# A graph layer whose message rows in device memory go from 528 to 576 bytes

## The chip, the cores and the metric

The kernel runs on one core of a Trainium2 chip. The metric is the device time of one execution in microseconds (us); lower is better. Three executions of the kernel before took 1601.38, 1608.49 and 1611.1 us, median 1608.49 us.

## The reference

A graph has 6250 nodes with 128 features each and 106250 directed edges, sorted by `dst`. Each edge has 128 features of its own. Cut to what matters:

```
h   = softplus(edge_attr @ W1 + b1) - log(2)      # 106250 x 128
w   = h @ W2 + b2                                 # 106250 x 128
msg = x[dst] * w                                  # 106250 x 128
agg = segment_sum(msg, src, 6250)                 # add each message to row src
out = layernorm(x + agg, eps=1e-5)                # 6250 x 128
```

All is float32. The edges are sorted by the node that is read (`dst`), not by the node that is summed into (`src`), so messages have to be moved between the two orders.

## The kernel before, in words

The 106250 edges are cut into 208 groups of 512 (`GROUP`), four tiles of 128. The groups make five chunks (`CHUNKS` = 52, 52, 52, 36, 16 groups). The nodes make 49 blocks of 128.

For each group g the engines do this. SyncE (SP) issues the loads: 512 rows of edge features (L471), 128 rows of `x` from the lowest `dst` of the group on (`window_x`, L491), and the group's `dst` numbers (`id_rows`, L481). TensorE (PE) transposes the edge features (L1180), multiplies by W1 (L1188), gathers `x[dst]` by multiplying a one-hot matrix with the window split in three bf16 parts (L1201), and multiplies by W2 (L1210, L1215). ScalarE (ACT) and VectorE (DVE) do the softplus and the evictions; DVE makes the messages (`msg`, L997), ACT writes beside each message the place of its node in its block (L722). GpSimd (POOL) then scatters the group with four indirect DMAs (L639), each of which writes 128 rows of `msg` to computed rows of the tensor `messages` in device memory. A buffer of `msg` (four of them, `DEPTH`) may be written again once its scatter has landed (semaphores `scattered`).

A row of `messages` has `WIDTH` float32 numbers: 128 of the message, one with the node's place in its block, and padding. `WIDTH` was 132: rows of 528 bytes. `messages` is sorted by block of nodes: each block has room for a whole number of 128-row tiles in each chunk (6, 5, 4, 3 or 2 of them). Two chunks' worth of room is used in turn, and the last chunk has its own.

Room that the scatter may leave unwritten must hold zeros. Before the first chunk POOL issues eight DMAs that fill part of `messages` with zeros (L603); in steps 4 to 31 SP issues 28 more for the second chunk, one in each step (L541). Each of them moves runs of 12 rows (`FILL_ROWS`), read from the tile `zeros`, of which only the first 1 to 32 partitions are used:

```
place[:, r0:r1, :].rearrange("b (m r) w -> b m (r w)", r=FILL_ROWS),
zeros[0:n, :].unsqueeze(1).broadcast_to(
    [n, (r1 - r0) // FILL_ROWS, FILL_ROWS * WIDTH])
```

The runs start at rows whose number is a multiple of 4. The eight DMAs of POOL are issued before anything else of the loop: the loads of the first groups on SP's queue run beside them. The scatter of chunk c waits for the fill of its room (`prefilled`).

A chunk behind, the messages are summed. An item is one to three blocks of one chunk: at most six tiles. `load_region` (L500) on SP reads an item's rows, for each partition the k rows that follow each other, with k the tiles of a block:

```
return messages[block_row(c, b):block_row(c, b + n), :].rearrange(
    "(b p k) w -> p b (k w)", b=n, p=P)
```

DVE turns the places into a one-hot matrix (`hot`, L1008), PE multiplies it with the messages (`ps_y`, L1245), which reads the first 128 numbers of each row, and DVE adds the result to `y_sb` (L1022). Four region buffers are in turn. There are 214 such loads. Items of the fourth chunk (c = 3) are summed from group 200 on and beyond; those of the last chunk stand behind the loop, with the layernorm.

The order of work on each engine is written out in the program: in step s each engine does its part for groups s, s-1, s-2 or s-3, and the items of the step.

Of the kernel before, what the change touches and what calls it, by code (L numbers as in the profile page):

```python
# [9 lines left out]
P = 128  # L10
# [7 lines left out]
SPLITS = 3  # L18
BLOCKS = 49
KINDS = BLOCKS + 1  # L20
WIDTH = P + 4
CHUNKS = (52, 52, 52, 36, 16)

# [12 lines left out]
def gnn_program(nc, x, src, dst, edge, w1, b1, w2, b2, out):  # L37
# [60 lines left out]
    def rows_of(c):  # L98
        return sum(cap(c, b) for b in range(KINDS))
# [4 lines left out]
    def chunk_row(c):  # L104
        return c % BUFFERS * buffer_rows
# [18 lines left out]
    with ctx:  # L124
        def sb(name, shape, dtype):
            return ctx.enter_context(nc.sbuf_tensor(name, shape, dtype))
# [9 lines left out]

        messages = nc.dram_tensor("messages", (sorted_rows, WIDTH), fp32, kind="Internal").ap()
        dst_ids = nc.dram_tensor("dst_ids", (groups, GROUP), u8, kind="Internal").ap()
# [15 lines left out]
        kind_row = sb("kind_row", [P, KINDS], bf16)  # L154
        zeros = sb("zeros", [P, FILL_ROWS * WIDTH], fp32)
        w1_sb = sb("w1_sb", [P, P], fp32)
# [52 lines left out]
        x_dst = sb("x_dst", [P, 2, GROUP], fp32)  # L209
        msg = sb("msg", [P, DEPTH, TILES, WIDTH], fp32)  # L210

        region = sb("region", [P, REGIONS, ITEM_TILES, WIDTH], fp32)
        hot = sb("hot", [P, HOTS, ITEM_TILES, P], fp32)
# [161 lines left out]
        def fills(c, rows_at_once):  # L375

            found = []
            for (low, high), same in groupby(range(BLOCKS), lambda b: (least(c, b), cap(c, b))):
                same = list(same)
                for b in same[::ENGINES]:  # L380
# [4 lines left out]
                    for r0 in range(low, high, step):  # L385
# [3 lines left out]
                            zeros[0:n, :].unsqueeze(1).broadcast_to(  # L389
                                [n, (r1 - r0) // FILL_ROWS, FILL_ROWS * WIDTH])))  # L390
            r0, r1 = chunk_row(c) + rows_of(c), chunk_row(c) + buffer_rows
            if r1 > r0:
                r = (r1 - r0) // 32
                assert r <= FILL_ROWS
                found.append((messages[r0:r1, :].rearrange("(p r) w -> p (r w)", p=32),
                              zeros[0:32, 0:r * WIDTH]))
            return found
# [961 lines left out]
```

## Time and profile before

| | us |
|---|---|
| three executions | 1601.38, 1608.49, 1611.1 |
| their median | 1608.49 |
| the profiled execution | 1602.42 |
| its span, first to last instruction | 1600.5 |
| PE busy in the span | 1104.1 |
| DVE, POOL and ACT busy | 907.8, 901.3, 691.3 |
| bytes moved by DMA | 234.10 MB, 146 GB/s over the span |
| mean granted TensorE clock | 0.86 |

The profile is that of one execution. Its own time, 1602.42 us, is 1.9 us more than its span, for what lies around the instructions. Busy time is that of instructions; the DMA share is the mean busy share of the 16 DMA engines that move the data. A wait is put down to what ended it ("remote" or "another core or an unknown queue" where the profile found no event that did; there is one core here). "issue" is time in which an engine waited for nothing that the profile shows.

### The profile page before, as it was taken

The page shows a single profiled execution, that of the slowest core. Times are in us where ns is not written, and L with a number is a line of the kernel's source. Part 1 is how long each engine was busy: PE and PEld are TensorE (multiplying, and loading weights), DVE is VectorE, ACT ScalarE, POOL GpSimd, SP SyncE. Part 2 cuts the span into 40 slices and gives each one's busy share as a digit, 9 for nine tenths or more (in the row PEclk, how much of TensorE's full clock was granted, in tenths as well). Part 3 has the DMA queues.
Part 4 walks back from the last instruction along what each step waited for, and adds up shares of the span by engine and source line. Part 5 has one row for each costly group of instructions (what it writes and reads, how often), then busy time and mean ns, then how long its engine had stood idle before and what let it go on. Part 6 is the DMA issues. An engine that isn't in the chain of part 4 may idle for free.

```text
span 1600.5 us, 24875 instructions
## 1 busy us (share of the span) xinstructions
PE 1104.1 (69%) x7916; PEld 890.5 (56%) x7916; DVE 907.8 (57%) x2043; ACT 691.3 (43%) x1319; POOL 901.3 (56%) x856
## 2 busy tenths in 40 slices
PE   0135666665577887787768878768688988767663
PEld 0023445444456676666546766657466777557663
DVE  7235445464364676574446766655466775456556
ACT  0024445444453454454445544444454444453124
POOL 2017666656576776656666766656566766654400
PEclk9768887788887898988888988979889999789998
DMA  9748685433354555454345655544256656356554
GB/s 118 75 85 191 160 171 126 109 104 103 93 162 140 154 168 161 150 155 145 112 137 159 186 161 163 154 124 148 92 168 198 210 174 186 105 152 188 162 158 144
DMA packets 163887, 234.10 MB, mean 146 GB/s; under 512 B 28179, under 2 KB 94648, under 8 KB 163755
## 3 DMA queue, kind: packets, MB, share of 16 engines
q1 hardware_dynamic: 135547, 169.48, 39.7%
q0 software_dynamic: 28208, 63.01, 14.1%
q8 instruction: 65, 1.06, 0.3%
q14 instruction: 67, 0.55, 0.1%
HBM read 159.37 MB, written 73.01 MB: 145 GB/s over the span
## 4 chain that ended last, share of the span: by engine, by line
PE 32%; another core or an unknown queue 22%; issue 15%; ACT 10%; DVE 8%; DMA 6%; SPq 6%; POOL 1%; DVEq 0%; ACTq 0%; POOLq 0%
PE ps_y L1245 10%; PE ps_w L1215 6%; PE ps_x L1201 5%; PE ps_h L1188 5%; ACT softlog L701 3%; PE ps_t L1180 3%; ACT softlog L704 3%; DMA dst_ids<-id_out 3%; DMA region<-messages 2%; DVE hot L1008 2%; ACT x_dst L712 2%; PE ps_w L1210 1%; DVE y_sb L1022 1%; SPq L471 1%
## 5 line engine op out<-in xcount | busy, mean ns | idle before, releaser
L639 POOL DMA_INDIRECT messages<-msg,row_idx x832 | 892.3, 1072 | 612.2 <-DVE msg L997 382.9
L1245 PEld LDWEIGHTS ps_y<-region,hot 128*128 128x128 f32 x2024 | 266.8, 206 | 157.2 <-DVE y_sb L1022 81.8
L1245 PE MATMUL ps_y<-region,hot 128*128 128x128 f32 x2024 | 279.5, 292 | 73.5 <-DVE y_sb L1022 50.0
L692 ACT ACTIVATE edge_t<-ps_t 128x512 f32<-128x512 f32 x208 | 123.7, 595 | 441.0 <-remote 247.7
L997 DVE TENSOR_TENSOR msg<-ps_w,x_dst 128x512 f32<-128x512 f32 x208 | 142.6, 686 | 289.9 <-remote 228.2
L1215 PE MATMUL ps_w<-w_sb,soft 128*128 128x128 f32 x1664 | 268.4, 302 | 41.7 <-issue 40.1
L1215 PEld LDWEIGHTS ps_w<-w_sb,soft 128*128 128x128 f32 x1664 | 255.0, 215 | 66.3 <-issue 59.0
L712 ACT ACTIVATE x_dst<-ps_x 128x512 f32<-128x512 f32 x208 | 122.4, 588 | 326.0 <-remote 253.7
L1201 PE MATMUL ps_x<-window_x,onehot 128*128 128x128 bf16 x832 | 171.4, 234 | 121.7 <-ACT x_dst L712 66.4
L1188 PE MATMUL ps_h<-edge_t,w_sb 128*128 128x512 f32 x416 | 250.7, 686 | 4.5 <-issue 4.1
L1180 PE MATMUL ps_t<-ident,edge_sb 128*128 128x128 f32 x832 | 152.6, 308 | 144.8 <-DMA edge_sb<-in_edge_attr 69.7
L987 DVE SCALAR_TENSOR_TENSOR soft<-ps_h,b_neg,softlog 128x512 f32<-128x512 f32 x208 | 154.8, 744 | 125.7 <-ACT softlog L706 80.6
L1180 PEld LDWEIGHTS ps_t<-ident,edge_sb 128*128 128x128 f32 x832 | 113.2, 160 | 160.7 <-issue 88.4
L1201 PEld LDWEIGHTS ps_x<-window_x,onehot 128*128 128x128 bf16 x832 | 98.1, 118 | 186.8 <-issue 179.2
L1008 DVE TENSOR_TENSOR hot<-lane_row,region 128x640 f32<-128x640 f32 (+2 forms) x214 | 173.6, 826 | 48.6 <-DMA region<-messages 46.1
L1201 PE MATMUL ps_x<-window_low,onehot 128*128 128x128 bf16 x832 | 170.9, 231 | 13.3 <-issue 13.2
L1201 PE MATMUL ps_x<-window_rest,onehot 128*128 128x128 bf16 x832 | 171.8, 235 | 11.4 <-issue 10.9
L701 ACT ACTIVATE softlog<-ps_h,b_col 128x512 f32<-128x512 f32 x208 | 142.9, 687 | 56.5 <-PE ps_h L1188 23.0
L706 ACT ACTIVATE softlog<-softlog,one 128x512 f32<-128x512 f32 x208 | 150.3, 722 | 6.8
L704 ACT ACTIVATE softlog<-softlog 128x512 f32<-128x512 f32 x208 | 131.2, 631 | 6.6
L1022 DVE TENSOR_TENSOR y_sb<-ps_y,y_sb 128x128 f32<-128x128 f32 (+3 forms) x132 | 47.7, 362 | 124.3 <-remote 113.2
L980 DVE TENSOR_SCALAR onehot<-id_rows,lane 128x512 bf16<-128x512 uint8 x208 | 102.0, 490 | 22.3 <-DMA id_rows<-dst_ids 19.9
(118 smaller groups left out, 932.5 us busy)
## 6 DMA issues: line engine op xcount, KB each, us to landing
edge_sb<-in_edge_attr SPq DMA_DIRECT2D x208, 256.0 KB
region<-messages SPq DMA_DIRECT2D x116, 330.0 KB
region<-messages SPq DMA_DIRECT2D x57, 396.0 KB
window_x<-in_x SPq DMA_DIRECT2D x208, 64.0 KB
id_rows<-dst_ids SPq DMA_DIRECT2D x208, 64.0 KB
messages<-msg,row_idx POOLq DMA_INDIRECT x832
region<-messages SPq DMA_DIRECT2D x40, 264.0 KB
messages<-zeros POOLq DMA_DIRECT2D x2, 2079.0 KB, 53.2
```

The source lines that it names most:

```text
L639: pool.indirect_dma_start(out=messages, out_offset=bass.IndirectOffsetOnAxis(ap=row_idx[:, j:j + 1], axis=0), in_=msg[:, b, q, :], in_offs ...
L701: nc.scalar.activation(part, ps_h[g % 2][:, :], ACT.Abs, bias=b1_col[:, 0:1]).then_inc(abs_done, 1)
L704: nc.scalar.activation(part, part, ACT.Exp, scale=-1.0).then_inc(exp_done, 1)
L706: nc.scalar.activation(part, part, ACT.Ln, bias=one[:, 0:1]).then_inc(log_ready, 1)
L712: nc.scalar.activation(x_dst[:, g % 2, :], ps_x[:, :], ACT.Copy).then_inc(x_dst_ready, 1)
L987: nc.vector.scalar_tensor_tensor(soft[:, g % 2, :], ps_h[g % 2][:, :], b1_neg[:, 0:1], softlog[:, g % 2, :], ALU.max, ALU.add).then_inc(so ...
L1008: nc.vector.tensor_tensor(hot[:, i % HOTS, 0:n * k, :], lanes, region[:, i % REGIONS, 0:n * k, P:P + 1].broadcast_to([P, n * k, P]), ALU.i ...
L1180: last = nc.tensor.transpose(ps_t[:, q * P:(q + 1) * P], edge_sb[:, b, q, :], ident[:, :])
L1188: nc.tensor.matmul(ps_h[g % 2][:, :], w1_sb[:, :], edge_t[:, g % 2, :], start=True, stop=True).then_inc(h_ready, 1)
L1201: last = nc.tensor.matmul(ps_x[:, q * P:(q + 1) * P], onehot[:, g % 2, q::TILES], part, start=(k == 0), stop=(k == SPLITS - 1))
L1215: last = nc.tensor.matmul(ps_w[g % 2][:, q * P:(q + 1) * P], soft[:, g % 2, q * P:(q + 1) * P], w2_sb[:, :], start=False, stop=True, skip_ ...
L1245: last = nc.tensor.matmul(into[:, a * feat:(a + 1) * feat], hot[:, i % HOTS, a * tiles + k, :], region[:, i % REGIONS, a * tiles + k, 0:feat],
```

## The change

One constant changes:

```diff
-WIDTH = P + 4
+WIDTH = P + 16
```

A row of `messages`, and with it of the tiles `msg` and `region`, takes 144 float32 numbers, 576 bytes, in place of 132, 528 bytes. 576 is nine times 64; 528 is eight times 64 and 16. So each row starts and ends on a multiple of 64 bytes, where before only each fourth row started on one. The 48 bytes that are added to a row are padding. No instruction, wait or order changes on PE, DVE, ACT or SP; sizes of transfers do. POOL's row of instructions at the start of the program, before (-) and after (+):

```order
@@ -6,12 +6,12 @@
 L597 UNCONDITIONAL_BRANCH
 L599 MEMSET repeated_ids 1x246
-L600 MEMSET zeros 128x1584
-L603 DMA messages<-zeros 11x21x1584
-L603 DMA messages<-zeros 24x1x1584
-L603 DMA messages<-zeros 32x1x1584
-L603 DMA messages<-zeros 16x21x1584 x2
-L603 DMA messages<-zeros 3x21x1584
-L603 DMA messages<-zeros 28x1x1584
-L603 DMA messages<-zeros 32x528
+L600 MEMSET zeros 128x1728
+L603 DMA messages<-zeros 11x21x1728
+L603 DMA messages<-zeros 24x1x1728
+L603 DMA messages<-zeros 32x1x1728
+L603 DMA messages<-zeros 16x21x1728 x2
+L603 DMA messages<-zeros 3x21x1728
+L603 DMA messages<-zeros 28x1x1728
+L603 DMA messages<-zeros 32x576
```

Nothing moves: the same eight fills stand in the same places, and each run of 12 rows has 1728 numbers (6912 bytes) in place of 1584 (6336 bytes). The first number is that of partitions of `zeros` read, the second how often.

## Rows read from the trace of the kernel before

**Rows 1.** Page, engines: busy us (share of the span) xinstructions; DMA in 40 slices; HBM.
```profile
span 1600.5 us, 24875 instructions
PE 1104.1 (69%) x7916; PEld 890.5 (56%) x7916; DVE 907.8 (57%) x2043; ACT 691.3 (43%) x1319; POOL 901.3 (56%) x856
DMA  9748685433354555454345655544256656356554
HBM read 159.37 MB, written 73.01 MB: 145 GB/s over the span
```

**Rows 2.** Waits over the span: us in total, times, longest us.
```profile
POOL messages L639 <- DVE msg L997: 382.9, 96, 99.7
ACT x_dst L712 <- remote: 253.7, 67, 9.4
DVE msg L997 <- remote: 228.2, 61, 8.8
DVE hot L1008 <- DMA region<-messages: 46.1, 32, 5.1
```

**Rows 3.** Timeline of 0 to 115 us: start us, us, engine, instruction, idle before it.
```profile
1.06 1.41 POOL L600 MEMSET zeros<- 128x1584 f32 x1
2.79 4.87 POOL L603 DMA_DIRECT2D messages<-zeros  x8 [0.31 <-POOL zeros L600]
53.98 8.71 SPq L471 DMA_DIRECT2D edge_sb<-in_edge_attr  x1
102.00 1.12 PE L1180 MATMUL ps_t<-ident,edge_sb 128*128 128x128 f32 x4 [48.69 <-DMA edge_sb<-in_edge_attr]
106.12 0.43 SPq L471 DMA_DIRECT2D edge_sb<-in_edge_attr  x1
109.80 1.11 POOL L639 DMA_INDIRECT messages<-msg,row_idx  x1 [99.68 <-DVE msg L997]
```

**Rows 4.** DMA of 0 to 105 us: queue's packets, MB, share; issues, KB, us to landing.
```profile
q0 software_dynamic: 1584, 6.72, 65.3%
...
messages<-zeros POOLq DMA_DIRECT2D x1, 66.0 KB, 97.1
```

**Rows 5.** Stretches: engines' busy us (x instructions), TensorE clock, DMA share, GB/s.
```profile
0.00:35.00 35.00, 1.62 (x6) 1.25 (x6) 26.15 (x70) 1.91 (x2) 9.02 (x24) 1.00 0.94 119
35.00:70.00 35.00, 4.66 (x16) 2.65 (x16) 14.06 (x52) 3.23 (x5) 0.00 (x0) 0.81 0.90 90
70.00:105.00 35.00, 3.00 (x10) 1.78 (x11) 4.41 (x9) 0.73 (x2) 0.00 (x0) 0.50 0.36 53
```

**Rows 6.** DMA queues of 285 to 450 us, then of 450 to 1440 us.
```profile
q1 hardware_dynamic: 11124, 10.10, 23.7%
q0 software_dynamic: 3347, 7.09, 12.2%
...
q1 hardware_dynamic: 85324, 112.42, 40.2%
q0 software_dynamic: 18751, 39.63, 11.1%
```

**Rows 7.** Stretches, L639 alone: us, busy us (x scatters), clock, DMA share, GB/s.
```profile
105.00:285.00 180.00, 114.43 (x106) 0.83 0.71 157
285.00:450.00 165.00, 98.77 (x102) 0.81 0.36 105
```

**Rows 8.** Page: most frequent region load, count and KB; the chain by engine.
```profile
region<-messages SPq DMA_DIRECT2D x116, 330.0 KB
PE 32%; another core or an unknown queue 22%; issue 15%; ACT 10%; DVE 8%; DMA 6%; SPq 6%; POOL 1%; DVEq 0%; ACTq 0%; POOLq 0%
```

**Rows 9.** Waits of 1440 to 1600 us; then pieces of the chain there.
```profile
DVE hot L1008 <- DMA region<-messages: 41.1, 27, 5.1
...
1510.81 4.93 DMA region<-messages
```

## The prediction

> **What bounds the kernel now.** I read the page's engine rows first, then the waits, then the trace in stretches, because the change touches only transfers. No engine is full: PE is busy in 69% of the span, and the DMA engines are mostly at 3 to 6 tenths, with 9 and 7 in the first two slices [rows 1]. So bytes that are added cost time only where something waits for a transfer. The waits say where that is. PE waits 48.7 us for edge features in one wait, at the start [rows 3]. DVE waits 46.1 us for regions, of which 41.1 us lie in 1440 to 1600 us [rows 2, 9]. In between the long waits are those of ACT and DVE with no known end (253.7 and 228.2 us), and POOL's for messages [rows 2]; POOL's includes 99.7 us at the start. The reader is to see three stages: a start of some 105 us that hangs on transfers, a loop of some 1400 us in which engines wait for each other, and an end in which regions are read faster than in the loop.
>
> **The start.** POOL issues the eight zero fills from 2.79 us on [rows 3]. The last one, 66.0 KB, is issued at the end of that row, near 7.1 us, and lands 97.1 us later, at 104.2 us [rows 3, 4]. Until then SP's own issues take up to 8.7 us each, against 0.43 us for the same load at 106.12 us, and the edge features that PE wants land only at 102.0 us [rows 3]. The first scatter starts at 109.80 us, after a message and not after a fill: POOL's wait ends with DVE's `msg` [rows 3]. So the fill holds the loads of the first groups, and through them everything. In these 105 us the fill's queue moved 6.72 MB in 65.3% of 16 engines, 0.653 x 16 x 105 = 1097 engine-us, that is 6.1 GB/s an engine; the same queue with the scatter moves 39.63 MB in 0.111 x 16 x 990 = 1758 engine-us, 22.5 GB/s an engine, later [rows 4, 6]. The fill is slow by its form: its source is a few partitions. Each run of it had 6336 = 99 x 64 bytes and started at a multiple of four rows, 2112 = 33 x 64 bytes, so it was on multiples of 64 before and can gain nothing there. Each run grows by 576/528 = 1.0909, the same runs in the same order. If the whole stretch of 104.2 - 2.8 = 101.4 us is paced by bytes, it grows by 9.2 us. The lower bound is 0, if packets or the way of issuing pace it: the last 35 us moved only 53 GB/s at a share of 0.36, where the first 35 us moved 119 GB/s [rows 5]. I take 8 us, since the queue's slow bytes are the same throughout and a thin tail fits fills that read three partitions.
>
> The memset of `zeros`, 1.41 us, for which the first fill waits, grows in proportion too: 0.1 us [rows 3]. The memset of the padding of `msg` writes 15 numbers for 3 per tile; POOL is idle for 99.68 us behind it, which hides it; without that cover it would be some tenths of a us [rows 3].
>
> **The loop.** The scatter's and the region's bytes grow by 9.09%. What does one of them cost an engine? From 285 to 450 us there are no regions and no fills: q1 carries edge features, windows and numbers, pieces that start on large powers of two, 10.10 MB in 0.237 x 16 x 165 = 626 engine-us: 16.1 GB/s. q0 carries the 528-byte rows of the scatter alone: 7.09 MB in 322 engine-us: 22.0 GB/s [rows 6]. Rows that are off the 64-byte multiples are moved faster per byte than aligned ones. From 450 to 1440 us q1 has regions beside the rest: 145 groups' worth of loads (10.10 MB / 26 = 0.388 MB each, so 56.3 MB at 16.1 GB/s, 3500 engine-us) leave 56.1 MB of regions in 6368 - 3500 = 2870 engine-us, 19.5 GB/s [rows 6]. I see no price on misaligned rows to win back, so the added bytes cost as bytes: the scatter is 11.1 points of share and the regions 2870/15840 = 18.1 points, and 9.09% of 29.2 is 2.7 points more, on 52.
>
> How much of that reaches the step? Compare 105 to 285 us (second fill running, share 0.71) with 285 to 450 us (share 0.36): 106 scatters in 180 us against 102 in 165 us, four a group, so 6.79 and 6.47 us a group [rows 7]. With 35 points more share the step is 0.32 us longer, and part of it is the start of the pipeline. 2.7 points give at most 0.32 x 2.7/35 = 0.025 us, 5 us over 208 groups. The lower bound is 0: no wait of the loop ends with a region or an edge load but some 5 us of DVE's [rows 2, 9]. I take 1.5 us, nearer 0, since a doubled share hardly moved the step. What hides the rest are the waits of the engines for each other. POOL's own time per scatter goes by descriptors, of which there are as many as before.
>
> Here the Trainium skill has a rule that speaks against the change: "DMA: Bandwidth & Descriptors", section "How a descriptor splits into AXI transactions". A descriptor is cut at multiples of 256 bytes, in beats of 32 bytes, and what lies between the 256-byte boundary below its start and the start is fetched for nothing. By it a row of 528 bytes takes 17 to 24 beats, 20.5 in the mean, a row of 576 bytes 18, 20, 22 or 24, mean 21: the scatter costs 2.4% more and not 9.1%, a region of five rows (86.5 to 93 beats) 7.5%, a run of the fill (201 to 216) 7.5%. 64 bytes is not the boundary that counts there. The estimate by that page is 7.5% of 101 us at the start and about two thirds of the rest, some 10 us instead of the 11 below. The rows cannot tell the two apart.
>
> **The end.** Most regions are 330 KB [rows 8] and become 360 KB; the others grow by the same part. In 1440 to 1600 us DVE waits 41.1 us for them, in 27 waits, and pieces of up to 5 us stand on the chain that ends last [rows 9]. If all of it is bytes: 3.7 us. If it is latency: 0. I take 1.5 us.
>
> **Sum.** 8 + 0.1 + 1.5 + 1.5 = 11.1 us. Against the profiled execution's own 1602.4 us that is 1613.5 us. The median of the runs shown lies 6.1 us above that execution, within their spread of 10 us; put on the median, 1608.5 + 11.1 = 1619.6 us, 0.7% slower.
>
> **The rivals.**
> *The fill is not paced by bytes.* For it: the thin last 35 us [rows 5]. Against it: 6.1 GB/s an engine while 94% of the engines' time is taken [rows 4, 5]. Then 3.1 us remain: 1611.6 us.
> *The loop feels the bytes.* The chain has 22% in waits with no known end and 6% in DMA [rows 8]. If the 22% (352 us) hang on transfers, and grow as the share does, 2.7/52 = 5.2%, that is 18 us in place of 1.5: 1636 us. For it: scatter buffers and window loads are waited for by just ACT and DVE. Against: the step at share 0.71 and at 0.36 [rows 7].
> *Aligned rows are cheaper (faster).* A write of 528 bytes begins or ends inside a 64-byte piece of memory; if such a piece costs a read and a write, completions of scatters come late, `msg` buffers come free late, and the 22% are that wait. If a tenth of the 352 us went, it is -35 us in the loop beside +9.6 elsewhere: 1583 us. It decides once it takes over 10 us off, and it needs the scatter's share to fall below 11.1% in spite of its bytes. For it: only that the trace doesn't name what ends those waits. Against: 22 GB/s an engine for misaligned rows, the best rate of any stretch [rows 6], and written bytes are 73.01 MB, about what the program writes, and read ones 159.37 MB [rows 1]. That the rows of the tensor don't start at a multiple of 64, because its base doesn't, falls in with "nothing gained": the bytes cost the same.
>
> **How the numbers follow.** Forecast (1613 to 1626 us) 0.57; fill not byte-paced 0.17; loop feels it 0.18; cheaper rows 0.08. The range leaves out the faster rival and what lies beyond the slow one: 1601 to 1637 us. About 1% is what a measurement tells from no change; that is 1592.4 and 1624.6 us. Faster by over 1%: 0.07. Slower: most of the loop rival and the upper end of the forecast, 0.25. Within: 0.68.
>
> **What would show it.** The 72.0 KB fill landing near 106 to 113 us after its issue, where it was 97.1; PE's first transposes after the long wait at 109 to 111 us, the first scatter near 118. The fill queue at 7.3 MB in 0 to 115 us. q0 at near 12% and 43.2 MB for the same groups in the loop, and 6.5 us a group. HBM read 166.0 and written 79.3 MB. DVE's waits for regions at the end 41 to 45 us. Wrong: a scatter share under 11%, or a loop whose step differs by over 0.1 us (20 us in all), or a start that doesn't move.

## The result and the profile after

Rows of 576 bytes take 1614.8 us (median of 16 runs) against 1603.24 us of the kernel before (16 runs): a ratio of 1.0068, 95% interval 1.0045 to 1.0091, so +10.9 us by the ratio. The forecast had +11.1 us. A second measurement (6 runs, below) gave more, 1.0154 with 1.0096 to 1.0212. The two differ by more than their intervals allow (0.0086, where the two intervals together allow 0.0062). Weighted by their intervals they give 1.0080, which is 13 us; it is used below as "pooled", but the true ratio may lie anywhere between the two. The sign and the order of the size are plain; that it is 11 us and not 14 or more is not.

The profiled execution of after took 1629.0 us, 14 us above the median of its runs, so its span isn't to be held against the one of before. What can be held against it are single stages. The page of after: first the span, then DMA and HBM:

```profile
span 1626.9 us, 24875 instructions
...
DMA packets 163887, 247.11 MB, mean 152 GB/s; under 512 B 28179, under 2 KB 94648, under 8 KB 163755
...
HBM read 166.03 MB, written 79.35 MB: 151 GB/s over the span
```

The bytes are those forecast (166.0 and 79.3 MB), in as many instructions as before. Where they cost time is seen at the start. The timeline of after, as [rows 3]:

```profile
1.06 1.53 POOL L600 MEMSET zeros<- 128x1728 f32 x1
2.90 4.86 POOL L603 DMA_DIRECT2D messages<-zeros  x8 [0.31 <-POOL zeros L600]
105.47 1.12 PE L1180 MATMUL ps_t<-ident,edge_sb 128*128 128x128 f32 x4 [52.02 <-DMA edge_sb<-in_edge_attr]
113.86 1.05 POOL L639 DMA_INDIRECT messages<-msg,row_idx  x1 [103.47 <-DVE msg L997]
```

And the DMA of its first 115 us, as [rows 4]: the fill's queue, and the last fill with the us to its landing:

```profile
q0 software_dynamic: 1584, 7.33, 66.2%
messages<-zeros POOLq DMA_DIRECT2D x1, 72.0 KB, 105.1
```

The last fill lands 105.1 us after its issue, where it took 97.1 us: 8.0 us more, 8.2% for 9.1% more bytes. PE's wait for edge features ends at 105.47 and not at 102.00 us, the first scatter starts at 113.86 and not at 109.80 us: 3.5 and 4.1 us later.

More of the 8 us comes in the groups behind, for SP's queue is held up until the fill is nearly through. SP's first quick issue behind the fill is the load of a window; in before, then in after:

```profile
105.23 0.38 SPq L491 DMA_DIRECT2D window_x<-in_x  x1
```

```profile
111.30 0.38 SPq L491 DMA_DIRECT2D window_x<-in_x  x1
```

It comes 6.1 us later. L639 alone, from 0 us to the moment at which 160 scatters (40 groups) have started: in before, then in after:

```profile
0.00:376.00 376.00, 166.86 (x160) 0.80 0.63 125
```

```profile
0.00:383.00 383.00, 162.64 (x160) 0.87 0.66 128
```

So after is 7 us behind by group 40, though the clock granted to TensorE was the higher one there (0.87 against 0.80). This figure is good to some 4 us only: in two profiles of one kernel with 560 bytes (below) the 161st scatter starts at 380.6 and 385.2 us. Two stretches of after behind the fill, L639 alone, without regions and with the second fill, as [rows 7] but 10 us later:

```profile
115.00:295.00 180.00, 109.51 (x105) 0.81 0.74 162
295.00:460.00 165.00, 98.22 (x102) 0.82 0.37 111
```

In the second, 102 scatters in 165 us are 6.47 us a group, as in before. The count is of whole scatters, and one more or less is 0.06 us a group. In the loop proper, DMA queues of 450 to 1440 us in after, as [rows 6]:

```profile
q1 hardware_dynamic: 84192, 115.35, 40.2%
q0 software_dynamic: 18646, 43.01, 11.7%
```

The scatter's share goes from 11.1% to 11.7%, that of the queue with the regions stays at 40.2%. At the end DVE waits 44.6 us for regions, where it was 41.1 us [rows 9]; waits of after, 1467 to 1627 us:

```profile
DVE hot L1008 <- DMA region<-messages: 44.6, 30, 5.3
```

### The profile page after: what moved, and what is told of

It is laid out like the page before. It is cut to its first block, busy times and chain, and to the rows that moved or that the text cites. A ratio compares the mean times of both kernels' runs of the same rounds, so it can differ in the third digit from the quotient of the medians.

```text
span 1626.9 us, 24875 instructions
## 1 busy us (share of the span) xinstructions
PE 1120.3 (69%) x7916; PEld 903.3 (56%) x7916; DVE 909.9 (56%) x2043; ACT 693.1 (43%) x1319; POOL 889.9 (55%) x856
## 2 busy tenths in 40 slices
DMA packets 163887, 247.11 MB, mean 152 GB/s; under 512 B 28179, under 2 KB 94648, under 8 KB 163755
## 4 chain that ended last, share of the span: by engine, by line
PE 35%; another core or an unknown queue 18%; issue 16%; DVE 9%; ACT 8%; DMA 6%; SPq 6%; DVEq 1%; POOL 1%; ACTq 0%; POOLq 0%
PE ps_y L1245 12%; PE ps_w L1215 7%; PE ps_x L1201 6%; PE ps_h L1188 6%; PE ps_t L1180 3%; ACT softlog L701 3%; ACT softlog L704 3%; DMA dst_ids<-id_out 2%; DMA region<-messages 2%; DVE hot L1008 2%; ACT x_dst L712 2%; PE ps_w L1210 2%; SPq L448 1%; DVE y_sb L1022 1%
## 5 line engine op out<-in xcount | busy, mean ns | idle before, releaser
L639 POOL DMA_INDIRECT messages<-msg,row_idx x832 | 880.6, 1058 | 650.5 <-DVE msg L997 405.1
L1245 PEld LDWEIGHTS ps_y<-region,hot 128*128 128x128 f32 x2024 | 278.1, 213 | 173.6 <-issue 101.0
L1245 PE MATMUL ps_y<-region,hot 128*128 128x128 f32 x2024 | 294.1, 301 | 81.4 <-DVE y_sb L1022 43.1
L1201 PE MATMUL ps_x<-window_x,onehot 128*128 128x128 bf16 x832 | 175.9, 238 | 105.3 <-ACT x_dst L712 71.9
L1201 PE MATMUL ps_x<-window_low,onehot 128*128 128x128 bf16 x832 | 175.2, 235 | 12.0 <-issue 11.8
L1201 PE MATMUL ps_x<-window_rest,onehot 128*128 128x128 bf16 x832 | 175.7, 238 | 10.7 <-issue 10.6
## 6 DMA issues: line engine op xcount, KB each, us to landing
messages<-zeros POOLq DMA_DIRECT2D x2, 2268.0 KB, 60.7
```

The source lines that it names most:

```text
L639: pool.indirect_dma_start(out=messages, out_offset=bass.IndirectOffsetOnAxis(ap=row_idx[:, j:j + 1], axis=0), in_=msg[:, b, q, :], in_offs ...
L1201: last = nc.tensor.matmul(ps_x[:, q * P:(q + 1) * P], onehot[:, g % 2, q::TILES], part, start=(k == 0), stop=(k == SPLITS - 1))
L1245: last = nc.tensor.matmul(into[:, a * feat:(a + 1) * feat], hot[:, i % HOTS, a * tiles + k, :], region[:, i % REGIONS, a * tiles + k, 0:feat],
```

## The experiments

Three theories. **S**: the change costs time at the start, since the zero fill is paced by its bytes, and little elsewhere. **L**: the loop pays for the bytes of the scatter and the regions. **A**: rows that begin off the multiples of 64 bytes have a price, which 576 saves and which hides a part of what the bytes cost. Ratios are to the kernel before on the same chip, with their 95% interval.

### The fill alone made larger

Rows stay 528 bytes. In `fills`, for the first chunk:

```diff
-lambda b: (least(c, b), cap(c, b))
+lambda b: (least(c, b) - (0 if c else 24), cap(c, b))
```

> Rows stay 528 bytes. Only the zero fill ahead of the first chunk is made larger, by 24 rows in each of the 49 blocks (about 9.3% more fill bytes, as much as the change adds to it); the scatter and the regions are as before. Theory S (the change costs its time at the start, because the fill is paced by bytes): 7 to 9 us slower than before, fill landing 8 to 9 us later. Theory L (the loop pays for the bytes): 0 to 1 us. Theory A (aligned rows win something back that hides a larger price of bytes): says nothing here but that the fill's price is its own.

Measured: 1.0044 (1.0011 to 1.0077), +7 us, for 9.2% more bytes of the first fill. The DMA of its first 115 us, then its first scatter, and its scatters up to 383 us:

```profile
q0 software_dynamic: 1728, 7.34, 64.5%
...
messages<-zeros POOLq DMA_DIRECT2D x1, 66.0 KB, 105.3
```

```profile
114.17 1.06 POOL L639 DMA_INDIRECT messages<-msg,row_idx  x1 [104.02 <-DVE msg L997]
```

```profile
0.00:383.00 383.00, 169.84 (x160) 0.85 0.63 124
```

The fill's queue moved what it moves in after (7.34 against 7.33 MB), the last fill landed at 105.3 against 105.1 us, the first scatter started within 0.3 us of it, and 160 scatters were under way by 383 us as there. SP's first quick window load comes at 112.21 us (111.30 in after). With rows of 528 bytes in scatter and regions this kernel has the start of after. The two fills have the same bytes in a different number of packets, 1728 here and 1584 in after, and land together: it is the bytes that count and not the packets. S holds for the start, and the price of the fill alone is told apart from no change.

### Other widths with the slow fill

`WIDTH = P + 12` (560 bytes), the change itself again, and `WIDTH = P + 20` (592 bytes). Rows of 624 bytes (`P + 28`), which were to show the price at twice the change, gave no time: their tiles do not fit into SBUF.

> Rows of 560 bytes: 6.1% more bytes than 528, but like 528 not a multiple of 64 (8 x 64 + 48), so only each fourth row starts on one. Theory S, all is bytes: two thirds of what 576 cost, +7 us, ratio about 1.0045. Theory A, rows of 576 gain by their alignment: 560 has bytes without the gain and is at least as slow as 576, +11 us or more.

> Rows of 560 bytes again, since the first result (1.008) was above that of 576 bytes though its bytes are fewer. Theory S (bytes alone): +7 us, ratio 1.0045, below that of 576 in the same job. Theory A (a start off the multiples of 64 has a price that 576 saves): again as slow as 576 or slower.

> The change itself again, beside 560 and 624 on the same chip. Both theories: ratio near 1.0068.

> Rows of 592 bytes, 12.1% more than 528, 9.25 x 64, so off the multiples of 64 like 528 and 560. Theory S, bytes alone: the fill 12 us later in its landing, the time 4/3 of what 576 costs (0.8% pooled over both measurements), ratio 1.010 to 1.011. Theory A, a price on misaligned rows of the size by which 560 lies above its share (0.3%, 5 us): 1.014 or more.

| bytes a row | multiple of 64 | last fill lands, us | first scatter, us | ratio |
|---|---|---|---|---|
| 528 | no | 97.1 | 109.80 | 1 |
| 560 | no | 101.6, 102.5 | 112.6, 111.4 | 1.008 (1.0048 to 1.0112), 1.0086 (1.0053 to 1.0119) |
| 576 | yes | 105.1, 105.4 | 113.9, 114.2 | 1.0068 (1.0045 to 1.0091), 1.0154 (1.0096 to 1.0212) |
| 592 | no | 107.5 | 117.1 | 1.0133 (1.0084 to 1.0182) |

The landing goes by the bytes: +4.5 to 5.4, +8.0 to 8.3 and +10.4 us for 6.1, 9.1 and 12.1% more, 0.74 to 0.91 us for each per cent, with no step at the aligned width. SP's first quick window load shows the same at 109.1, 109.1 (560), 111.3, 111.9 (576) and 114.6 us (592), against 105.2. The ratios are less tidy. 560 lies above the 1.0045 that S expected of it, twice, by some 6 us; 592 lies above 1.010 by less than its interval, and below the 1.014 that A asked for, but its interval holds both. The excess of 560 is what A would say. Against A stands the one direct pair: on the same chip 560 gave 1.0086 and 576 gave 1.0154, so 560 was the faster of the two, where A had it as slow or slower. The intervals overlap a little. These kernels alone do not settle A.

The scatter's rate can be looked at by itself. The DMA queue of the scatter in 450 to 1440 us with rows of 560 bytes (first run), then of 576 (second run):

```profile
q0 software_dynamic: 18666, 41.84, 11.6%
```

```profile
q0 software_dynamic: 18624, 42.95, 11.6%
```

At 16 engines and 990 us these are 22.8 and 23.4 GB/s an engine, where 528 had 22.5 [rows 6]. So 9.1% more bytes cost the scatter 5 to 6% more of the engines' time, and rows of 576 bytes are moved some 3% faster per byte than rows of 560. It is a gain on half a point of DMA share. That it is one of alignment is not shown, for 640 bytes, also a multiple of 64, has no such gain over 592. The same queue and stretch with 592 and with 640 bytes, both with the spread fill of the next section:

```profile
q0 software_dynamic: 27609, 43.61, 12.4%
```

```profile
q0 software_dynamic: 27264, 46.57, 13.1%
```

These are 22.2 and 22.4 GB/s an engine, where 528 bytes with that fill had 22.7. By an estimate from the count of beats in the Trainium skill, "DMA: Bandwidth & Descriptors", section "How a descriptor splits into AXI transactions", a row would cost the engines 4.9% more with 560 bytes, 2.4% with 576 and 7.3% with 640. The measured 5% for 560 agrees with it; the 5 to 6% for 576 and the 23% for 640 (21% more bytes) do not. The scatter writes these rows, and by its words the page tells of reads.

### The fill from many partitions

The same rows of zeros in as many DMAs, but in runs of 3 rows, read from 84 to 128 partitions of `zeros` in place of 1 to 32. Cut to what matters; the last fill, of 66.0 KB, is spread over 128 partitions too:

```diff
-FILL_ROWS = 12
+FILL_ROWS = 3
...
-place[:, r0:r1, :].rearrange("b (m r) w -> b m (r w)", r=FILL_ROWS),
-zeros[0:n, :].unsqueeze(1).broadcast_to(
-    [n, (r1 - r0) // FILL_ROWS, FILL_ROWS * WIDTH])))
+m = (r1 - r0) // FILL_ROWS
+place[:, r0:r1, :].rearrange("b (m r) w -> m b (r w)", r=FILL_ROWS),
+zeros[0:m, :].unsqueeze(1).broadcast_to([m, n, FILL_ROWS * WIDTH])))
```

> Rows of 528 bytes, the same fill but in runs of 3 rows that are read from 84 to 128 partitions of the zero tile, in place of runs of 12 rows from 1 to 32 partitions. If the fill was slow by the few partitions it read (theory S), it ends within 20 to 40 us in place of 104, the first scatter starts 35 to 55 us earlier (VectorE's own work of the start, 45 us, then bounds it), and the kernel takes about 1560 us, ratio 0.965 to 0.98. If the fill is paced by its writes into device memory, nothing moves by over 5 us.

> As the kernel with the spread fill, with rows of 576 bytes. Theory S: the start no longer hangs on the fill's bytes, so 576 costs against 528 only the loop's and the end's terms, 1.5 + 1.5 us, +3 us, at most 9. Theory L: the full difference of the change stays, +11 us.

> The spread fill with rows of 560 bytes, off the multiples of 64; the start does not hang on bytes there. Theory S: between 528 (0.972) and 576 (0.973), so 0.972 to 0.973. Theory A (misalignment priced in the loop): above 576, 0.976 or more.

> The spread fill with rows of 592 bytes, off the multiples of 64, between 576 (0.973) and 640 (0.977), both aligned. Theory S: on the line between them, 0.974. Theory A: above both, 0.979 or more.

> The kernel with the spread fill (528 bytes: 1556 us, 576 bytes: 1555 us) with rows of 640 bytes, 21% more bytes in the scatter and in the regions. Theory S with loop and end terms near nothing: 1555 to 1563 us, ratio to the kernel before 0.972 to 0.977. Theory L: the loop's and the end's terms of the forecast, 3 us at 9%, give +7 us; at their upper bounds, 9 us, +20 us, ratio about 0.985.

| bytes a row | multiple of 64 | first scatter, us | ratio |
|---|---|---|---|
| 528 | no | 60.7 | 0.972 (0.9669 to 0.977) |
| 560 | no | 60.8 | 0.9689 (0.9645 to 0.9733) |
| 576 | yes | 60.8 | 0.973 (0.9687 to 0.9772) |
| 592 | no | 60.9 | 0.9686 (0.9636 to 0.9737) |
| 640 | yes | 60.9 | 0.9771 (0.9719 to 0.9822) |

With 528 bytes the kernel takes 1556.27 us, 2.8% less than before. The DMA of its first 115 us, the last fill; then the timeline of the kernel with 560 bytes, where POOL's wait ends with DVE's row numbers:

```profile
messages<-zeros POOLq DMA_DIRECT2D x1, 66.0 KB, 34.4
```

```profile
60.75 1.05 POOL L639 DMA_INDIRECT messages<-msg,row_idx  x1 [49.98 <-DVE row_idx L921]
```

The fill lands after 34.4 us in place of 97.1, the first scatter starts 49 us earlier, and DVE's own work bounds it. From there the width does nothing to the start, and hardly to the time: 528 and 576 differ by 0.1%, at intervals of 0.5%. Both misaligned widths, 560 and 592, are below the aligned ones. A would have had them above, at 0.976 and 0.979; both intervals end below that. So the excess of 560 with the slow fill is hardly a price on misaligned rows in scatter and regions. One thing weakens this: the table's rows come from three chips (528 and 576 from one, 640 from another, 560 and 592 from a third), and the two measurements of the change itself gave 1.0068 and 1.0154. L's upper bound (0.985 for 640) lies just outside the interval; a term of 0.5% at 640 bytes, 21% more bytes, is possible and agrees with the forecast's 3 us for 9%.

### Few partitions or long runs?

The spread fill changed two things at once. This kernel has its short runs of 3 rows, but reads the large fills from the first 3, 11 or 16 partitions again. By the code a fill of a single block (three of the eight, the lines `24x1`, `32x1` and `28x1` of the change) reads `zeros[0:1]`, one partition, in before as here. Only the last fill is spread over 128 partitions. Cut:

```diff
-FILL_ROWS = 12
+FILL_ROWS = 3
...
```

> Rows of 528 bytes, the fill in runs of 3 rows as in the kernel with the spread fill, but read as before from the first 3, 11 or 16 partitions (only the fills of single blocks spread). It tells what made the spread fill fast. If the few source partitions pace the fill: it lands near 97 us after its issue again and the time is that of the kernel before, ratio 0.995 to 1.005. If the long runs of 6336 bytes were what was slow: as the spread fill, 0.972.

Measured: 1.0041 (0.9997 to 1.0084). Its last fill and its first scatter:

```profile
messages<-zeros POOLq DMA_DIRECT2D x1, 66.0 KB, 99.2
```

```profile
107.81 1.06 POOL L639 DMA_INDIRECT messages<-msg,row_idx  x1 [97.53 <-DVE msg L997]
```

Runs of 1584 bytes from few partitions land at 99.2 us, from many at 34.4 us. The rates say the same. The fill's queue in 10 to 60 us of before, then of this kernel, and in 5 to 35 us of the spread one:

```profile
q0 software_dynamic: 883, 4.77, 95.4%
```

```profile
q0 software_dynamic: 1126, 4.62, 95.1%
```

```profile
q0 software_dynamic: 1686, 6.56, 79.1%
```

These are 95, 92 and 219 GB/s, or 6.2, 6.1 and 17.3 GB/s an engine. In the two slow ones all 16 engines are taken for 95% of the time, so it is not that few partitions leave engines idle; each engine is slow. The length of the runs is not the reason. What stays beside the number of partitions is the order of the writes: the spread fill goes through the blocks for each partition, the others through the rows of a block, and no run takes the two apart. The Trainium skill, "SBUF — State Buffer", section "Door 1: The DMA port swizzle", says that the ports which the partitions reach set a transfer's rate, with about 109 GB/s for partitions 0 to 15. The measured 95 and 92 GB/s, from 16 partitions and fewer, agree with it.

### Both fills larger

As the first experiment, with 24 rows a block more in the second fill too:

```diff
-lambda b: (least(c, b), cap(c, b))
+lambda b: (least(c, b) - 24, cap(c, b))
```

> Rows of 528 bytes, both zero fills larger by 24 rows a block (9.3 and about 9.2% more bytes): the first on POOL's queue ahead of the loop, as in the run with the first alone (1.0044), the second, on SP's queue in steps 4 to 31, too. It tells whether the difference between that run and 576 bytes (1.008 pooled) is the second fill, which the spread kernels made cheap as well. If it is: ratio 1.007 to 1.009. If the second fill is hidden by the loop, as the forecast had it: 1.004 to 1.005 again, and the step in 115 to 295 us is that of the kernel before.

Measured: 1.0065 (1.0026 to 1.0105). This lies between the two answers, and its interval holds both. The time does not decide whether the second fill takes a share. The profile points to a share. L639 alone while the second fill runs, with the first fill larger alone, then with both:

```profile
115.00:295.00 180.00, 119.52 (x110) 0.78 0.72 161
```

```profile
115.00:295.00 180.00, 112.39 (x104) 0.78 0.65 158
```

Both kernels have their first scatter within 0.6 us of each other, at the same granted clock. Six scatters fewer are some 10 us. In the other profiles with rows of 528 bytes and the second fill as it was, 106 (before, 105 to 285 us) and 108 (short runs) were under way, in after 105. These are single executions, so it is a pointer to a few us and no proof.

## Why the prediction was right

**The price at the start** was the main term, 8 us, and the fill's landing moved by 8.0 us. That it is paced by its bytes, and that the scatter and the regions have no part in it, is shown: 9.2% more fill with nothing else gave the same landing, the same first scatter and, within the noise, the same lag at group 40, and +7 us (2 to 12). That the few source partitions make it slow, and not the long runs, is what the pair of short runs and spread fill says, with the order of the writes left open.

**How the lag arrives** was foretold wrongly in detail. I expected PE's first transposes at 109 to 111 us and the first scatter near 118 us, as if all were pushed by the end of the fill. They came at 105.47 and 113.86 us. The edge features that PE waits for were issued at 53.98 us [rows 3], in after at 50.10 us, long before the fill ended, and share the engines with it; only part of the lag stands at that point. SP's loads for the groups behind, which its queue issues only when the fill is nearly through, come 6.1 us later. The landing "106 to 113 us after its issue" was a slip too: 97.1 + 8 is 105.1.

**The loop**: 1.5 us taken, bounds 0 and 5. The step without regions is the same within one scatter of 102. From the 161st to the 801st scatter the profiles take 1078 to 1103 us with rows of 528 bytes (five of them), 1075 to 1096 with 576 (three) and 1099 with 640: differences of the width drown in those between executions. The spread kernels give 0.1% between 528 and 576 bytes, which is 1.6 us within some 10 us either way. No run contradicts the term, none is fine enough to show it. The bound was read from the step with and without the second fill and took that fill as it was; that it grows by 9.1% as well has no term in the sum, and the run with both fills larger hints at a few us for it. The q0 share near 12% and its 43.2 MB were 11.7% and 43.01 MB. One reading behind this term was wrong: that misaligned rows are moved faster per byte than aligned ones compared two queues with different work. On the scatter's own queue 576 bytes have 23.4 GB/s an engine and 528 have 22.5.

**The end**: 1.5 us taken, between 0 and 3.7. The growth of DVE's waits for regions by 3.5 us says nothing by itself: in the last 160 us of five profiles with rows of 528 bytes these waits are 39.7 to 48.0 us. The time from the 801st scatter to the end of the span says more: 142.4 to 151.0 us with 528 bytes (five profiles, mean 146.7), 147.6 to 151.0 with 576 (three, mean 149.3), 150.2 and 154.3 with 592, 154.4 with 640. A line through all fourteen profiles rises by 3.4 us for the 48 bytes, with a standard error of 0.9. So the end is paced mostly by bytes, and 1.5 us was too little by some 2 us.

**The rivals.** "Not paced by bytes" falls with the landing. "The loop feels the bytes", with 18 us, falls with the spread kernels: 21% more bytes cost 0.5% there, and at most some 1.3% by the two intervals, where 18 us for 9.1% would be 2.6%. "Aligned rows are cheaper" had 3% in the scatter's rate at 576 bytes, none at 640, and no time: it was to decide from 10 us on.

**What stays open.** The parts come to less than the whole. The fill alone is 1.0044, both fills 1.0065, and 576 bytes 1.0080 pooled; 560 bytes cost as much as 576. The intervals touch each other, so this may be the noise of the measurement, or a few us that the slow second fill costs when it grows. The runs don't tell which. With an end that costs 2 us more than taken, a second fill without a term, and a second measurement of the change at 1.0154, the agreement of 11.1 with 10.9 us is in part luck; the mechanism of the main term is not.

## What to carry to other kernels

Padding a row is free only where nobody waits for the bytes: look for the one transfer on the path, here a fill of zeros that no busy time points to, and price the change there. Look at how many partitions a transfer reads that broadcasts a tile, and fold the repeated dimension onto partitions first (84 or more in place of 16 or fewer): here that was worth 2.8%, where alignment was worth nothing that could be measured. Before a claim that aligned rows are faster, measure a neighbour that is not aligned and has nearly as many bytes.

## What was not expected of the hardware

The zero fill ran at 6.1 GB/s an engine on a queue that scatters rows at 22.5 [rows 4, 6]; the same queue with the source on 84 to 128 partitions ended a fill of nearly the same bytes in a third of the time (34.4 against 97.1 us). While it ran, SP's own issues took up to 8.71 us where the same load later took 0.43 us [rows 3].

Rows of 592 bytes change the number of packets. The page of that kernel, and of the one with 640 bytes and the spread fill:

```profile
DMA packets 177199, 251.44 MB, mean 153 GB/s; under 512 B 28179, under 2 KB 107960, under 8 KB 177067
```

```profile
DMA packets 180605, 264.42 MB, mean 167 GB/s; under 512 B 28012, under 2 KB 112084, under 8 KB 180473
```

177199 is 13312 more than the 163887 of after: 832 scatters times 16 engines. The sizes of the packets in the traces say why. The eight rows that an engine writes for one scatter are one packet of 4224, 4480 or 4608 bytes with rows of 528, 560 or 576 bytes; with 592 they are two, of 4144 and 592 bytes, and with 640 two, of 4480 and 640 bytes. The fill with runs of 1584 bytes has packets of three runs (4752 bytes), with runs of 1920 bytes three as well (5760 bytes). So it is not the size of the whole that splits it, for 4752 bytes stay together where 8 x 592 = 4736 do not. All these sizes fit one rule: a packet takes pieces until it is over some size, and is then closed. That size lies between 4032 bytes (seven rows of 576, the packet goes on) and 4144 bytes (seven rows of 592, it is closed). Seven rows of 528 or 560 bytes are below it, six of 640 (3840) and two runs of 1584 or 1920 too.

The scatter's share rose for the second packet: its queue in 450 to 1440 us of the kernel with 592 bytes:

```profile
q0 software_dynamic: 28000, 44.22, 12.6%
```

That is 22.2 GB/s an engine against 23.4 at 576 bytes. Time was not lost by it where it could be seen: with the spread fill 592 bytes are as fast as any other width.
